# Four PSUM banks for the weight turns, the LayerNorm scaling on VectorE, a first block set up earlier, and all mask tiles read by VectorE

### What is the reference?

```python
x = x + xattn(_layernorm(x), ctx_1024, ctx_1024, mask, Wq, bq, Wk, bk, Wv, bv)   # acted on here
x = x + attn(_layernorm(x), ...)     # untouched
x = x + ffn(_layernorm(x), ...)      # untouched

def xattn(query, key, value, mask, Wq, bq, Wk, bk, Wv, bv):
    q = query @ Wq + bq              # query: 2 x 512 x 512
    k = key @ Wk + bk                # key:   2 x 8192 x 512
    v = value @ Wv + bv
    scores = where(mask, q @ k.T / sqrt(512), -inf)     # mask: 512 x 8192 bool
    return softmax(scores) @ v
```

### What was edited?

The turns of the weights rotate over four PSUM banks in place of two. The scaling of x moves from ScalarE (`activation` with scale and bias) to VectorE (`tensor_scalar`, subtract and multiply), so that the small `offset` operation goes. GpSimd no longer adds up mask tiles 1 and 2; VectorE reads all four with `seen`, at other places in its order. The products for c (`chl`) move into the setup of the first block, between the turns of the context, on TensorE and ScalarE. VectorE's order in the front is changed.

```diff
@@ -109,9 +109,8 @@
         chl = m.sb("wqbk_halves", [P, DC, 2], F32R)
         c = m.sb("c", [P, NT])
         stats, mv = m.sb("stats", [P, NT, 6]), m.sb("mv", [P, NT, 2])
-        varp, std, rstd, offset = (m.sb(n, [P, NT]) for n in ("varp", "std", "rstd", "offset"))
+        varp, std, rstd = (m.sb(n, [P, NT]) for n in ("varp", "std", "rstd"))
         red, act_f = m.sb("red", [P, QT, NB]), m.sb("act_f", [P, NB])
-        red_pair = m.sb("red_pair", [P, 2, NB, 2])
         lower, grid = m.sb("lower", [P, NB, NB]), m.sb("grid", [P, NB, NB])
         iota_i, iota, rank, number = m.sb("iota_i", [P, NB], I32), m.sb("iota", [P, NB]), m.sb("rank", [P, NB]), m.sb("number", [P, NB])
         order, total = m.sb("order", [P, NB]), m.sb("total", [P, 1])
@@ -123,12 +122,12 @@
         pool_step, dve_step = m.sem("a_pool_step"), m.sem("a_dve_step")
         b_turned, b_split, side_ready, side_copied = m.sem("b_turned"), m.sem("b_split"), m.sem("side_ready"), m.sem("side_copied")
         side_turned, bias_col, chl_ready = m.sem("side_turned"), m.sem("g_bias_ready"), m.sem("chl_ready")
-        var_ready, std_ready, offset_ready, xn_ready = (m.sem(n) for n in ("var_ready", "std_ready", "offset_ready", "xn_ready"))
+        var_ready, std_ready, xn_ready = (m.sem(n) for n in ("var_ready", "std_ready", "xn_ready"))
         w_turned, w_hi, w_lo = m.sem("w_turned"), m.sem("w_hi"), m.sem("w_lo")
         x_turned, x_hi, x_lo = m.sem("x_turned"), m.sem("x_hi"), m.sem("x_lo")
         m_ready, m_hi, m_lo = m.sem("m_ready"), m.sem("m_hi"), m.sem("m_lo")
         g_ready, g_hi, g_lo = m.sem("g_ready"), m.sem("g_hi_ready"), m.sem("g_lo_ready")
-        red_v, red_p, any_ready, live_set = m.sem("red_v"), m.sem("red_p"), m.sem("any_ready"), m.sem("live_set")
+        red_v, any_ready, live_set = m.sem("red_v"), m.sem("any_ready"), m.sem("live_set")
         c_ready, c_copied, c_turned, c_read = m.sem("c_ready"), m.sem("c_copied"), m.sem("c_turned"), m.sem("c_read")
 
         ctx_in = [m.sem(f"ctx_in{s}") for s in range(B)]
@@ -143,6 +142,7 @@
         pv_ready, acc_done, l_step = m.sem("pv_ready"), m.sem("acc_done"), m.sem("l_step")
         SCORE, PT, PV, TURN = 0, 2, 4, 6
         XW, MB, GB, SMALL, COLS = 0, 2, 4, 6, 7
+        WB = 4
         halves = ((0, 0), (1, 0), (0, 1))
 
         TURNS = {1: ((0, 1, 0), (0, 1, 1)), 2: ((0, 1, 2), (0, 1, 3)), 5: ((1, 0, 0), (1, 0, 1)), 6: ((1, 0, 2), (1, 0, 3))}
@@ -241,15 +241,6 @@
                 pool.memset(l_run[:], 0.0).then_inc(state_set, 1)
                 pool.wait_ge(state_set, 2)
 
-                for t in (1, 2):
-                    pool.wait_ge(mask_in[t], 16)
-                    words = mask_rows[t].bitcast(I32).rearrange("p (b w) -> p b w", b=NB)
-                    n = KB // 8
-                    while n >= 2:
-                        link(pool.tensor_tensor(words[:, :, 0:n], words[:, :, 0:n], words[:, :, n:2 * n], ALU.add))
-                        n //= 2
-                    pool.tensor_copy(red_pair[:, t - 1], words[:, :, 0:2]).then_inc(red_p, 1)
-
                 def mask_bias(r, q):
                     if q == 0:
                         pool.wait_ge(mblk_in, r * 16 + 16)
@@ -322,10 +313,10 @@
                 for i in range(2 * DC):
                     w, e = divmod(i, DC)
                     pe.wait_ge(w_in[w], 16)
-                    if i >= 2:
-                        pe.wait_ge(w_lo, i - 1)
+                    if i >= WB:
+                        pe.wait_ge(w_lo, i - WB + 1)
                     for d in range(DC):
-                        ins = pe.transpose(ps[:, XW + i % 2, d * P:(d + 1) * P], wraw[:, w, d, e * P:(e + 1) * P], ident[:])
+                        ins = pe.transpose(ps[:, XW + i % WB, d * P:(d + 1) * P], wraw[:, w, d, e * P:(e + 1) * P], ident[:])
                     ins.then_inc(w_turned, 1)
                 wT = [[[h[:, (w * DC + e) // 2, (e % 2) * 512:(e % 2) * 512 + 512] for e in range(DC)] for w in range(2)]
                       for h in (wThi, wTlo)]
@@ -398,22 +389,10 @@
                     if i < DC:
                         turn_norm(QT + i)
                     if i == DC - 1:
-                        pe.wait_ge(red_v, 2)
-                        pe.wait_ge(red_p, 2)
-                        seen = [red[:, 0], red[:, 3]] + [red_pair[:, i, :, a] for i in range(2) for a in range(2)]
-                        for n, rows in enumerate(seen):
-                            ins = pe.matmul(ps[:, COLS, 64:64 + NB], T["ones"][:], rows, start=n == 0, stop=n == len(seen) - 1)
+                        pe.wait_ge(red_v, QT)
+                        for t in range(QT):
+                            ins = pe.matmul(ps[:, COLS, 64:64 + NB], T["ones"][:], red[:, t], start=t == 0, stop=t == QT - 1)
                         ins.then_inc(any_ready, 1)
-                pe.wait_ge(chl_ready, 1)
-                for half in range(2):
-                    n = 0
-                    for d in range(DC):
-                        for h in (xnThi, xnTlo):
-                            ins = pe.matmul(ps[0:2, MB + half], chl[:, d], h[:, d, half * 512:half * 512 + 512], start=n == 0,
-                                            stop=n == 2 * DC - 1)
-                            n += 1
-                    ins.then_inc(c_ready, 1)
-
                 def turn(r, s, g):
 
                     n = s * DC + g
@@ -479,8 +458,18 @@
                             value(r, u - 2)
 
                 count = blocks(pe)
-                for g in range(DC):
-                    turn(1, 0, g)
+                turn(1, 0, 0)
+                turn(1, 0, 1)
+                pe.wait_ge(chl_ready, 1)
+                for half in range(2):
+                    n = 0
+                    for d in range(DC):
+                        for h in (xnThi, xnTlo):
+                            ins = pe.matmul(ps[0:2, MB + half], chl[:, d], h[:, d, half * 512:half * 512 + 512], start=n == 0,
+                                            stop=n == 2 * DC - 1)
+                            n += 1
+                    ins.then_inc(c_ready, 1)
+                    turn(1, 0, 2 + half)
                 pe.wait_ge(g_lo, 2 * DC)
                 pe.wait_ge(c_copied, 2)
                 step(1)
@@ -498,17 +487,12 @@
 
                 def weights_hi(i):
                     act.wait_ge(w_turned, i + 1)
-                    act.copy(wThi[:, i // 2, (i % 2) * 512:(i % 2) * 512 + 512], ps[:, XW + i % 2]).then_inc(w_hi, 1)
+                    act.copy(wThi[:, i // 2, (i % 2) * 512:(i % 2) * 512 + 512], ps[:, XW + i % WB]).then_inc(w_hi, 1)
 
                 def deviation(b):
                     act.wait_ge(var_ready, b + 1)
                     at = slice(b * QT, (b + 1) * QT)
                     act.activation(std[:, at], varp[:, at], ACT.Sqrt).then_inc(std_ready, 1)
-
-                def normed(t):
-                    act.wait_ge(offset_ready, t // QT + 1)
-                    act.activation(xn[:, t], x[:, t], ACT.Identity, bias=offset[:, t:t + 1],
-                                   scale=rstd[:, t:t + 1]).then_inc(xn_ready, 1)
 
                 def product_hi(i):
                     act.wait_ge(m_ready, i + 1)
@@ -531,11 +515,7 @@
                     act.copy(sides[:, w], ps[0:2, GB + w]).then_inc(side_copied, 1)
                 deviation(0)
                 product_hi(0)
-                normed(0)
-                normed(1)
                 product_hi(1)
-                normed(2)
-                normed(3)
                 norm_hi(0)
                 norm_hi(1)
                 product_hi(2)
@@ -543,19 +523,11 @@
                 norm_hi(3)
                 deviation(1)
                 product_hi(3)
-                for t in range(QT, NT):
-                    normed(t)
                 act.wait_ge(bias_col, 1)
                 for i in range(2 * DC):
                     query_hi(i)
                     if i < DC:
                         norm_hi(QT + i)
-                for half in range(2):
-                    act.wait_ge(c_ready, half + 1)
-                    if half == 0:
-                        act.wait_ge(x_turned, NT)
-                    act.copy(crow[:, half * 512:half * 512 + 512], ps[0:2, MB + half]).then_inc(c_copied, 1)
-
                 def context_hi(r, s, g):
                     act.wait_ge(turned[s], r * DC + g + 1)
                     if g == 0:
@@ -584,8 +556,13 @@
                             probs_hi(r, u - 1)
 
                 count = blocks(act)
-                for g in range(DC):
-                    context_hi(1, 0, g)
+                act.wait_ge(x_turned, NT)
+                context_hi(1, 0, 0)
+                context_hi(1, 0, 1)
+                for half in range(2):
+                    act.wait_ge(c_ready, half + 1)
+                    act.copy(crow[:, half * 512:half * 512 + 512], ps[0:2, MB + half]).then_inc(c_copied, 1)
+                    context_hi(1, 0, 2 + half)
                 step(1)
                 taken(act, count, step)
```

(26 more changed lines are left out.)

### Where does the old version spend its time?

One profiled execution on the slowest core, in us unless ns is written; L12 is line 12 of the kernel. 1 busy time (PEld: TensorE's weight loads), 2 busy tenths in 40 slices (PEclk: granted clock), 3 DMA queues, 4 the chain that ended last, 5 costly groups with the idle time before them and its releaser, 6 DMA issues. The chain is left out here.

```text
span 951.2 us, 13517 instructions
## 1 busy us (share of the span) xinstructions
PE 881.5 (93%) x4727; PEld 734.6 (77%) x4727; DVE 460.1 (48%) x1013; ACT 250.7 (26%) x525; POOL 286.0 (30%) x254
## 2 busy tenths in 40 slices
PE   6898999999998986999967989999999999989997
PEld 3777888888877564655635789999999999967886
DVE  4654444434446555466507783232232232257787
ACT  3523323322322272465552320000000000043321
POOL 2308822223202004223223022534435243003333
PEclk9998999999999995699997979999999999999999
DMA  8122111111100006445304011121221210000001
GB/s 343 66 100 100 56 57 45 55 44 55 44 0 1 1 12 166 102 102 119 86 3 134 1 45 45 44 88 44 66 66 44 88 44 0 0 1 1 23 23 44
DMA packets 49481, 56.10 MB, mean 59 GB/s; under 512 B 5528, under 2 KB 34080, under 8 KB 48928
## 3 DMA queue, kind: packets, MB, share of 16 engines
q1 hardware_dynamic: 47392, 55.37, 19.6%
q0 software_dynamic: 2048, 0.20, 0.2%
HBM read 40.68 MB, written 2.10 MB: 45 GB/s over the span
## 5 line engine op out<-in xcount | busy, mean ns | idle before, releaser
L1499 DVE SCALAR_TENSOR_TENSOR acc<-ps,w,acc 128x384 f32<-128x384 f32 x128 | 78.6, 618 | 180.9 <-PE ps L1576 180.9
L1226 DVE CUSTOM_DVE_ANT_0 ps<-ps,tri 128x128 f32<-128x128 f32 (+3 forms) x128 | 62.4, 506 | 53.3 <-PE ps L1093 53.1
L1576 PE MATMUL ps<-expert_hi,xn3T_hi 128*128 128x384 f32 x256 | 87.6, 342 | 0.0
L1576 PE MATMUL ps<-expert_hi,xn3T_lo 128*128 128x384 f32 x256 | 87.3, 341 | 0.0
L1576 PE MATMUL ps<-expert_lo,xn3T_hi 128*128 128x384 f32 x256 | 87.2, 341 | 0.0
L1576 PE MATMUL ps<-Wv_hi,xn3T_hi 128*128 128x384 f32 x256 | 85.6, 334 | 0.0
L1576 PE MATMUL ps<-Wv_hi,xn3T_lo 128*128 128x384 f32 x256 | 85.6, 334 | 0.0
L1576 PE MATMUL ps<-Wv_lo,xn3T_hi 128*128 128x384 f32 x256 | 85.6, 334 | 0.0
L1790 DVE SCALAR_TENSOR_TENSOR x<-ps,w,x 128x512 f32<-128x512 f32 x96 | 68.3, 749 | 19.6 <-PE ps L1695 19.6
L1705 ACT COPY qkT<-ps 128x512 f32<-128x512 f32 x4 | 2.2, 595 | 261.5 <-PE ps L1646 261.5
L1093 PE MATMUL ps<-k,q 96*128 96x128 f32 (+3 forms) x128 | 54.5, 440 | 16.7 <-DMA k<-kT_hi 9.5
(11 more groups left out here) (338 smaller groups left out, 2145.2 us busy)
## 6 DMA issues: line engine op xcount, KB each, us to landing
ctx_raw<-in_ctx_dram SPq DMA_DIRECT2D x10, 1024.0 KB, 5.4
q<-qT_hi SPq DMA_DIRECT2D x32, 128.0 KB, 2.4
k<-kT_hi SPq DMA_DIRECT2D x32, 128.0 KB, 2.7
expert_raw<-in_qp_dram SPq DMA_DIRECT2D x16, 256.0 KB, 3.0
expert_raw<-in_kp_dram SPq DMA_DIRECT2D x16, 256.0 KB, 3.4
expert_raw<-in_vp_dram SPq DMA_DIRECT2D x16, 256.0 KB, 3.9
expert_out_raw<-in_op_dram SPq DMA_DIRECT2D x16, 256.0 KB, 4.4
x<-in_x_dram SPq DMA_DIRECT2D x2, 1024.0 KB, 11.2
```

Of the source, the lines that this page charges most:

```text
L1226: dve.tensor_tensor_reduce(out=ps[:, ROW + t % 2, 0:n], in0=ps[:, ROW + t % 2, 0:n], in1=tri[:, S - n:S], scale=1.0, scalar=LOWEST, op0=AL ...
L1499: dve.scalar_tensor_tensor(out=y[:, t], in0=ps[:, (t + 4) % 8, 0:Q3], scalar=w[:, t, bass.ds(r * 2 + (j - 2), 1)], in1=y[:, t], op0=ALU.mu ...
L1576: ins = pe.matmul(ps[:, (t + 4) % 8, 0:Q3], a[:, d, tile(t)], b[j][:, d], start=i == 0, stop=i == 3 * DC - 1)
```

### How long did it take before?

| what | value |
|---|---|
| time, median of three | 952.55 us |
| the profiled execution's own time | 953.06 us |
| its span | 951.2 us |
| TensorE busy | 881.5 us, 93% |
| VectorE busy | 460.1 us, 48% |
| ScalarE busy | 250.7 us, 26% |
| GpSimd busy | 286.0 us, 30% |
| mean granted TensorE clock | 0.956 |

### What was predicted before the run?

Bound by the front up to the first score, with TensorE 93% busy behind it: 2.1 + 2 + 1.6 - 0.7 = 5.0 us, plus 0.4 and 1.5, about 7, taken as 6.5; 946.0 us, range 942.8 to 949.3.

### What happened to the run time?

The kernel needs nearly the same time, 0.45% less.

The changed kernel takes 946.09 us, the median of ten executions (944.38 to 946.86); the kernel before, measured ten times beside it, takes 950.96 us (945.41 to 952.66). The ratio is 0.9955 with a 95% interval of 0.9933 to 0.9976: 4.3 us saved, between 2.3 and 6.4. The profiled executions are 6.2 us apart in the span, 951.2 and 945.0 us, and 6.2 us in their own times, 953.06 and 946.86 us. The profiled execution of the kernel before is slower than all ten of its timed ones, so the traces show more saved than the medians do.

What follows compares the result with a forecast made beforehand.

Steps and rivals of the forecast that it cites:

- Weight turns: Front, TensorE: four banks take away three waits of 0.71 us for the low part, 2.1 us, and bring 2.4 GHz earlier.
- an earlier rise to 2.4 GHz: Front, TensorE: turns without a break may bring 2.4 GHz before 19.9 us, worth another 2 us or so.
- Up to the queries: From the front's beginning to the start of the queries, at 40.6 us before: 5.0 us gained in all.
- The stretch of scaling and masks: VectorE before the queries: scaling starts 1.6 us earlier without GpSimd's adds; new scalings and mask reads lose 0.7 us.
- The mask operands and the block's setup: Behind the queries' start: four mask tiles for six operands save 0.4 us; c's products fill a wait, 1.5 us.
- The wait between the turns of the context: First block's setup, TensorE: c's products fill the 1.53 us wait between turns, counted as 1.5 us.
- The step that failed: Front to end: all gained or lost before the first score reaches the end, since TensorE is 93% busy.
- The slower outcome that the prediction held possible: Front: waits stay, VectorE's 7.6 us adds, less 2.1, 1.6 and 1.9: 2.0 us slower, 954.6 us; chance of slower 0.03.

### Why was the prediction right in its total and wrong in its parts?

The time forecast was 946.0 us, and 946.09 us was measured. That it came so close is luck, twice over. The forecast took 6.5 us off 952.55 us, but timed beside the changed kernel the kernel before took 950.96 us, and the saving was 4.3 us, between 2.3 and 6.4. And in the traces two misses of about the same size cancel. Call lead the time by which the same instruction comes earlier than in the kernel before: it grew to 11.6 us where the sum had about 7, and 4.7 us of it were lost again.

**Weight turns.** The prediction gave 2.1 us for three waits of TensorE (2.0 in the trace) and about 2 us for an earlier rise to 2.4 GHz. Mechanism and sign hold, the size is short: TensorE starts the first product 5.8 us earlier, at 16.29 us in place of 22.11. Other traces of the same turns put that start up to 1.0 us later with four banks and 0.7 us earlier with two, so the size is known to a microsecond or two. The transposes themselves had been at the low clock and got faster with it: 32 of them took 5.55 us without a break, where before they took 1.9 us for each eight. The four banks, with the earlier 2.4 GHz, are the main cause of the measured gain. Four banks given to the kernel before and nothing else took 943.38 us (ratio 0.9925, 0.9897 to 0.9952), and the changed kernel put back on two banks took 951.66 us (ratio 1.0015, 0.9995 to 1.0036), no gain at all. The rest of the change is not idle for that: on two banks it had a lead of 6.5 us at the second score, and lost 4.8 us of it in the way told below.

**Up to the queries,** the first matmuls of g, the prediction gave 5.0 us and 7.1 us were measured, 40.62 to 33.52 us. The stretch of scaling and masks added 1.3 us to the lead at the first product, where the forecast had netted 0.9 us. That GpSimd's adds held up operations of VectorE holds: with the adds back in the changed kernel two scalings took 3.37 us instead of 1.00, and the queries started at 39.7 us instead of 33.5. With the scaling left on ScalarE beside the same adds, and four banks, they started at 35.0 us. So the move of the scaling to VectorE pays only with the mask adds gone from GpSimd. That a mask read ahead of product_lo(1), VectorE's second low part of M, would delay something fits the trace: TensorE waits 1.46 us for a low part of xn just behind it, though no run moved that read. The scaling was priced as on ScalarE, 0.75 us, and took 0.50.

**The mask operands and the block's setup.** 0.4 us for four mask operands instead of six did not show: the lead was 7.10 us at the first query and 7.12 us at the last low part. The small matmuls took 0.96 us in place of 1.56, but TensorE then waited 0.93 us in place of 0.48 for a low part of xn from VectorE. The wait between the turns of the context was worth 1.5 us in the forecast and 1.8 us in the trace (lead 8.90 us at the first score). What was not in it: with that wait gone TensorE stayed at 2.4 GHz in the first two scores, and they took 2.7 us less, so that the lead was 11.63 us when the second was read.

**The step that failed** is the one that said that whatever the front gains before the first score reaches the end, since everything behind follows TensorE. The lead was 11.63 us at the second score and 6.89 us at the fourth. GpSimd's work on the first block had come 5.7 us earlier, its second subtraction at 76.37 us in place of 82.04, but VectorE's 128x8 operation for c 11.6 us earlier, at 76.62 us in place of 88.26. So the operation fell inside the 4.53 us subtraction; it took 4.31 us instead of 0.23, TensorE stood still for 2.93 us and then ran 3.7 us at 1.2 GHz. With that operation's input in PSUM, and nothing else changed, it took 0.23 us within the same subtraction and the kernel took 940.75 us (ratio to the kernel before 0.9922); with GpSimd held back until c was made, 939.98 us (0.9890), against 0.9955 for the changed kernel. The meeting thus cost 4.3 to 4.7 us of lead, two fifths of the 11.6 us that the front had gained. The setup of the block moved forward was what brought it on here: with c's products put back ahead of the turns the operation just missed the subtraction, took 0.23 us, and the kernel took 942.54 us. A quicker front alone did not: with four banks as the only change the operation came 1.6 us behind the subtraction and took 0.23 us.

**The slower outcome that the prediction held possible**, VectorE's 7.6 us of new work adding up on the path for 954.6 us, did not come about: the queries started 7.1 us earlier.

What stays open: the stage behind the loop, the same program in every kernel here, took from 670.5 to 675.6 us in the traces, and the kernel before ranged over 944.5 to 953.3 us in its runs. The granted clock of these two runs goes with it (0.964 and 0.955), but why it differs was not found. For this reason the saving by the medians, 4.3 us, and by the traces, 6.2 us, can't be told apart. The earlier setup of the block was not tried alone on the kernel before.

### What carries over to other kernels?

A ring of PSUM banks that is two deep can cost more than its waits: the gaps also keep TensorE at the low clock, and here the waits were 2.0 us and the whole effect about 5.8 us. Before a lead in one stage is booked at the end, look what runs on GpSimd at the place to which the work moves: a tiny VectorE operation that reads and writes SBUF can wait for a whole GpSimd instruction, and reading its input from PSUM took that away here. Scaling by VectorE did not go together with adds on GpSimd here; what taking away the adds alone would have given, with the scaling left on ScalarE, was not tried.

### What did the runs show of the hardware that was not expected?

- A VectorE `tensor_scalar` over 128x8 float32, SBUF to SBUF, took 0.23 us alone and 4.31 us when it started 0.25 us behind a GpSimd `tensor_tensor` of 128x2048; with its input in PSUM it took 0.23 us beside the same. `tensor_scalar` over 128x1 took 0.22 us beside GpSimd's adds of 128x512 (82.17 us in the changed kernel) and was not held up.
- TensorE fell to 1.2 GHz after a wait of 2.93 us, and in the kernel before after waits of 1.53 and 1.60 us with 1.23 us of transposes between them; in the changed kernel one wait of 1.63 us in front of the first score left it at 2.4 GHz.
- A scaling of 128x512 float32 by `tensor_scalar` on VectorE took 0.50 us from SBUF to SBUF, against 0.76 us by `activation` on ScalarE.
